# A second scratch that puts a chunk's two fields on the two halves of the partitions, so that the layer's output needs no doubling by a matmul

### Which function is being tuned?

```python
e = stack([tbl_f[ids[:, f]] for f in range(39)], axis=1)      # B x 39 x 16
x0 = xk = e
for W, b in ((w0, b0), (w1, b1), (w2, b2)):                   # W: 39 x K x 128, K = 39, 64, 64
    z = relu(einsum('bhd,bkd,hks->bsd', x0, xk, W) + b)
    if not the last layer:
        xk, direct = z[:, :64], z[:, 64:]                     # 64 fields go on, 64 go out
    else:
        direct = z
logit = sum(concatenate(directs, axis=1), axis=-1)            # B x 256
h = relu(concatenate([logit, dense_ctx], axis=1) @ W_top1 + b_top1)
y = relu(h @ W_top2 + b_top2) @ W_top3
```

### What does the change do?

A second DRAM scratch, `fan_dram`, holds per tile and piece 32 rows: 16 copies of the piece's first four fields, then 16 of its second four. It is filled from the first scratch by five DMAs a tile (`fan_out`), about one tile ahead of the loads. `load_bcast` reads every one of the 32 rows four times, so that a chunk's first field lands on partitions 0-63 and its second on 64-127. The weights are loaded in the same order. ScalarE now writes the 64 rows of xk straight from the accumulator to both halves of the xk bank in two activations, for both layers. `feed_twice` on TensorE, `xk_low_part` on VectorE (the low part that the doubling of layer 0's output needed) and their constants and semaphores are gone.

```diff
+FAN = 32
+FANNED = 16 * PIECES
+        fan_dram = nc.dram_tensor("fan_scratch", [BLOCKS, TILES, PIECES, FAN, PIECE * COLS], fp32)
...
+            def fan_out(i, q):
+
+                for k in range(PIECES):
+                    first, n = piece_of(k)
+                    sp.dma_start(fan(i, q, k, [[PIECE * COLS, FAN // 2], [FAN // 2 * PIECE * COLS, 2], [1, n * COLS]]),
+                                 source(i, first, q, [[0, FAN // 2], [PIECE * COLS, 2], [1, n * COLS]]))\
+                        .then_inc(fanned, 16)
...
             def load_bcast(i, q, k):
 
-                first = first_field(k)
-                n = min(PIECE, FIELDS - first - PIECE)
-                pairs = x0_bcast[:, k * PIECE:k * PIECE + n, :].rearrange("p c n -> p (c n)")
-                sp.dma_start(pairs, source(i, first, q, [[0, HALF], [PIECE * COLS, 2], [1, n * COLS]]))\
+                _, n = piece_of(k)
+                fields = x0_bcast[:, k * PIECE:k * PIECE + n, :].rearrange("p c n -> p (c n)")
+                sp.dma_start(fields, fan(i, q, k, [[PIECE * COLS, FAN], [0, P // FAN], [1, n * COLS]]))\
                     .then_inc(bcast_loaded[k], 16)
...
                     for k in range(PIECES):
 
                         sp.wait_ge(product_ready, number(i, second[(k + 1) * PIECE // GROUP - 1]) + 1)
-                        load_bcast(*((i, q + 1) if q < TILES - 1 else (i + 1, 0)), k)
+                        to = (i, q + 1) if q < TILES - 1 else (i + 1, 0)
+                        if k == 0:
+                            load_alone(*to)
+                            sp.wait_ge(fanned, FANNED * (TILES * i + q + 2))
+                        load_bcast(*to, k)
+                    if not (last and q >= 2):
+                        fan_out(*((i, q + 2) if q < 2 else (i + 1, q - 2)))
...
                 act.wait_ge(product_used, contracted)
-                if layer == 0:
-                    nc.scalar.activation(xk_parts[0:HALF, :], z_of(q)[0:HALF, :], ACT.Relu,
-                                         bias=bias[layer][0:HALF, :])
-                to = xk[1][0:HALF, :] if layer == 0 else xk_once[HALF:P, :]
-                nc.scalar.activation(to, z_of(q)[0:HALF, :], ACT.Relu,
-                                     bias=bias[layer][0:HALF, :]).then_inc(xk_once_ready[layer + 1], 1)
+                for half in range(2):
+                    last = nc.scalar.activation(xk[layer + 1][half * HALF:(half + 1) * HALF, :], z_of(q)[0:HALF, :],
+                                                ACT.Relu, bias=bias[layer][0:HALF, :])
+                last.then_inc(xk_ready[layer + 1], 1)
...
-            def xk_low_part(layer, tile):
-
-                dve.wait_ge(xk_once_ready[layer], tile + 1)
-                nc.vector.tensor_tensor(xk_parts[HALF:P, :], xk[layer][0:HALF, :],
-                                        xk_parts[0:HALF, :].bitcast(fp32), ALU.subtract)\
-                    .then_inc(xk1_parts_ready, 1)
...
-            def feed_twice(layer, tile):
-
-                if layer == 1:
-                    pe.wait_ge(xk1_parts_ready, tile + 1)
-                    last = nc.tensor.matmul(xk[1][:, :], twice_parts[:, :], xk_parts[:, :], start=True, stop=True)
-                else:
-                    pe.wait_ge(xk_once_ready[2], tile + 1)
-                    last = nc.tensor.matmul(xk[2][:, :], twice[:, :], xk_once[:, :], start=True, stop=True)
-                last.then_inc(xk_ready[layer], 1)
```

More of the change, by code:

```diff
@@ L59 @@
 EVAC_AFTER = 3
-XK_LOW_AT = 6
 CONTEXT = 16
@@ L277, in build @@
         xk = [None, ps("xk1", [P, COLS]), ps("xk2", [P, COLS])]
[L278 to L281, removed]
         wt1_ctx = sb("wt1_ctx", [P, HID1])
@@ L314, in build @@
         x0t_stored = sem("x0t_stored")
+        fanned = sem("fanned")
         pair_loaded = sem("pair_loaded")
@@ L325, in build @@
         z_evac = [sem(f"z{l}_evac") for l in range(3)]
-        xk_once_ready = [None, sem("xk1_once_ready"), sem("xk2_once_ready")]
-        xk1_parts_ready = sem("xk1_parts_ready")
         xk_ready = [None, sem("xk1_ready"), sem("xk2_ready")]
         w_twin_loaded = sem("w_twin_loaded")
-        twice_loaded = sem("twice_loaded")
         summed_10 = sem("summed_10")
@@ L337, in build, with source @@
         y_stored = sem("y_stored")
+        def source(i, row, q, dims):
+            at = x0t_dram[i, q, row, :]
+            return bass.AP(at.tensor, at.offset, dims)
         block = ctx.enter_context(nc.Block())
@@ L344, in _ @@
             sp.dma_start(ident[:], t["ident"]).then_inc(ident_loaded, 16)
-            sp.dma_start(twice[:], t["twice"]).then_inc(twice_loaded, 16)
-            sp.dma_start(logit_10[:], t["twice_parts"]).then_inc(twice_loaded, 16)
             def store_x0t(i, pairs_used=None):
@@ L360, in store_x0t @@
                 sp.wait_ge(x0t_stored, STORES * (i + 1))
-            def source(i, row, q, dims):
-                at = x0t_dram[i, q, row, :]
-                return bass.AP(at.tensor, at.offset, dims)
             def load_pair(i, q):
@@ L372, in load_pair, with piece_of, fan, load_alone @@
                     .then_inc(pair_loaded, 16)
+            def piece_of(k):
+                first = first_field(k)
+                return first, min(PIECE, FIELDS - first - PIECE)
+            def fan(i, q, k, dims):
+                at = fan_dram[i, q, k, 0, :]
+                return bass.AP(at.tensor, at.offset, dims)
+            def fan_out(i, q):
[4 more added lines that the diff above has]
+                        .then_inc(fanned, 16)
+            def load_alone(i, q):
+                sp.dma_start(x0_bcast[:, TWIN, :], source(i, ALONE, q, [[0, P], [1, COLS]])).then_inc(bcast_loaded[0], 16)
             def load_bcast(i, q, k):
-                first = first_field(k)
-                n = min(PIECE, FIELDS - first - PIECE)
-                pairs = x0_bcast[:, k * PIECE:k * PIECE + n, :].rearrange("p c n -> p (c n)")
-                sp.dma_start(pairs, source(i, first, q, [[0, HALF], [PIECE * COLS, 2], [1, n * COLS]]))\
+                _, n = piece_of(k)
+                fields = x0_bcast[:, k * PIECE:k * PIECE + n, :].rearrange("p c n -> p (c n)")
+                sp.dma_start(fields, fan(i, q, k, [[PIECE * COLS, FAN], [0, P // FAN], [1, n * COLS]]))\
                     .then_inc(bcast_loaded[k], 16)
-                if n < PIECE:
-                    sp.dma_start(x0_bcast[:, TWIN, :], source(i, ALONE, q, [[0, P], [1, COLS]]))\
-                        .then_inc(bcast_loaded[k], 16)
             store_x0t(0)
             load_pair(0, 0)
+            fan_out(0, 0)
             sp.wait_ge(w_made, 1)
             sp.wait_ge(w_twin_loaded, 16 * 2)
+            load_alone(0, 0)
+            sp.wait_ge(fanned, FANNED)
             for k in range(PIECES):
                 load_bcast(0, 0, k)
+            fan_out(0, 1)
             sp.wait_ge(product_ready, START_GROUPS)
@@ L446, in low_part @@
                     .then_inc(lo_ready[ON_POOL], 1)
-            nc.gpsimd.memset(xk_once[0:HALF, :], 0.0)
             nc.gpsimd.memset(wt1_ctx[:, :], 0.0)
@@ L518, in _ @@
                         n = min(PIECE, FIELDS - first)
-                        act.dma_start(w[j:P:2, k * PIECE:k * PIECE + n, :], by_field[:, first:first + n, :])\
+                        act.dma_start(w[j * HALF:(j + 1) * HALF, k * PIECE:k * PIECE + n, :],
+                                      by_field[:, first:first + n, :])\
                             .then_inc(cin_w_loaded, 16)
-                act.dma_start(w[1:P:2, TWIN, :], by_field[:, ALONE, :]).then_inc(cin_w_loaded, 16)
+                act.dma_start(w[HALF:P, TWIN, :], by_field[:, ALONE, :]).then_inc(cin_w_loaded, 16)
             for l in range(3):
@@ L553, in _ @@
                 at = place[layer, TWIN]
-                act.dma_start(w_hi[1:P:2, at, :].bitcast(fp32), w_lo[1:P:2, at, :].bitcast(fp32))\
+                act.dma_start(w_hi[HALF:P, at, :].bitcast(fp32), w_lo[HALF:P, at, :].bitcast(fp32))\
                     .then_inc(w_twin_loaded, 16)
@@ L707, in _ @@
             dve.wait_ge(cin_w_loaded, 16 * (2 * BANDS + 2 + 2 * (2 * PIECES + 1)))
-            nc.vector.tensor_add(w0_sum, w0_sum, w0_swapped).then_inc(w0_summed, 1)
-            dve.wait_ge(twice_loaded, 16 * 2)
-            nc.vector.tensor_copy(twice_parts[:], logit_10[:])
+            for c in range(PAIR_CHUNKS):
+                last = nc.vector.tensor_add(w0_sum[:, c, :], w0_sum[:, c, :], w0_swapped[:, c, :])
+            last.then_inc(w0_summed, 1)
             dve.wait_ge(w0_diag_loaded, 16)
@@ L750, in low_part, with make @@
                     .then_inc(lo_ready[ON_VECTOR], 1)
-            def xk_low_part(layer, tile):
-                dve.wait_ge(xk_once_ready[layer], tile + 1)
-                nc.vector.tensor_tensor(xk_parts[HALF:P, :], xk[layer][0:HALF, :],
-                                        xk_parts[0:HALF, :].bitcast(fp32), ALU.subtract)\
-                    .then_inc(xk1_parts_ready, 1)
```

(20 more changed lines are left out.)

### What did one profiled run look like?

The page is one execution under the profiler, slowest core; times in us unless marked ns, Lnnn a source line. Parts: engine busy times, 40 slices in busy tenths (PEclk is TensorE's granted clock), DMA queues, the critical chain, the costliest instruction groups (busy, mean ns, idle before and its releaser), DMA issues.

```text
span 2500.2 us, 31925 instructions
## 1 busy us (share of the span) xinstructions
PE 2412.0 (96%) x8832; PEld 1593.4 (64%) x8832; DVE 2282.4 (91%) x2074; ACT 1321.8 (53%) x1568; POOL 2137.7 (85%) x1303
## 2 busy tenths in 40 slices
PE   0799999999999999999999999999999999999998
PEld 0466666666666666666666666666666666666665
DVE  1699899898989989899898989989899898989986
ACT  1355555555555555555555555555555555555543
POOL 6899899898989989899898989989899898987654
PEclk9999999999999999999999999999999999999999
DMA  3745655554645636655555645635555555645631
GB/s 96 250 154 217 221 184 184 207 202 182 235 152 204 231 136 220 220 180 188 205 203 183 235 152 204 231 134 221 217 184 187 208 199 184 235 149 205 229 127 73
DMA packets 119943, 476.77 MB, mean 191 GB/s; under 512 B 22997, under 2 KB 55398, under 8 KB 79659
## 3 DMA queue, kind: packets, MB, share of 16 engines
q1 hardware_dynamic: 90784, 466.64, 50.3%
q0 software_dynamic: 19968, 5.15, 2.0%
q10 hardware_dynamic: 9163, 4.64, 0.7%
HBM read 468.55 MB, written 7.74 MB: 190 GB/s over the span
## 4 chain that ended last, share of the span: by engine, by line
PE 93%; POOL 4%; issue 1%; DVE 1%; DMA 1%; ACT 0%; POOLq 0%; DVEq 0%
PE z_bank L892 36%; PE z_bank L905 17%; PE z_bank L868 17%; PE z_bank L907 16%; POOL gathered_x L436 3%; PE xk L860 2%; PE side L924 2%; PE side L932 1%; POOL product_lo L444 1%; PE side L850 1%; PE xk L857 1%; DVE products L741 1%; DMA x_bcast<-x0t_scratch 0%; PE side L939 0%; DMA ids_all<-in_ids 0%
## 5 line engine op out<-in xcount | busy, mean ns | idle before, releaser
L444 POOL TENSOR_TENSOR product_lo<-products,product_hi 128x1024 fp32r<-128x1024 f32 (+1 forms) x640 | 1523.5, 2396 | 197.1 <-ACT product_hi L581 184.0
L741 DVE TENSOR_TENSOR products<-xk,x_bcast 128x1024 f32<-128x1024 f32 x1024 | 1210.2, 1216 | 15.5 <-PE xk L860 7.6
L581 ACT CAST product_hi<-products 128x1024 fp32r<-128x1024 f32 (+1 forms) x640 | 672.1, 1050 | 762.0 <-DVE products L741 742.2
L892 PE MATMUL z_bank<-products,w_whole 128*128 128x512 f32 (+1 forms) x2176 | 1026.7, 594 | 3.0 <-DVE products L741 3.0
L905 PE MATMUL z_bank<-product_hi,w_hi 128*128 128x512 f32 (+1 forms) x1920 | 826.9, 442 | 18.1 <-ACT product_hi L581 18.1
L436 POOL DMA_INDIRECT gathered_x<-in_tbl,ids_now x624 | 608.2, 975 | 143.6 <-issue 127.8
L868 PE MATMUL z_bank<-product_lo,w_hi 128*128 128x512 f32 (+1 forms) x1920 | 726.1, 459 | 0.3
L907 PE MATMUL z_bank<-product_hi,w_lo 128*128 128x512 f32 (+1 forms) x1792 | 702.9, 392 | 0.0
L892 PEld LDWEIGHTS z_bank<-products,w_whole 128*128 128x128 f32 (+1 forms) x2176 | 407.4, 189 | 309.9 <-issue 263.8
L868 PEld LDWEIGHTS z_bank<-product_lo,w_hi 128*128 128x128 f32 (+1 forms) x1920 | 360.7, 189 | 208.8 <-issue 152.6
L905 PEld LDWEIGHTS z_bank<-product_hi,w_hi 128*128 128x128 f32 (+1 forms) x1920 | 361.7, 188 | 147.2 <-issue 65.3
(11 more groups left out here) (41 smaller groups left out, 698.3 us busy)
## 6 DMA issues: line engine op xcount, KB each, us to landing
x_bcast<-x0t_scratch SPq DMA_DIRECT2D x256, 1024.0 KB, 5.7
x_pair<-x0t_scratch SPq DMA_DIRECT2D x64, 1638.0 KB
x_bcast<-x0t_scratch SPq DMA_DIRECT2D x64, 768.0 KB, 4.8
x_bcast<-x0t_scratch SPq DMA_DIRECT2D x64, 256.0 KB, 4.7
x_stack<-x0t_scratch SPq DMA_DIRECT2D x64, 234.0 KB
gathered_x<-in_tbl,ids_now POOLq DMA_INDIRECT x624, 3.5
x0t_scratch<-x0t SPq DMA_DIRECT2D x16, 256.0 KB
x0t_scratch<-x0t SPq DMA_DIRECT2D x16, 160.0 KB
```

Of the source, the lines that this page charges most:

```text
L444: nc.gpsimd.tensor_tensor(product_lo[0:r, at, 0:group.n, :], product_of(i, group, group.c, group.n), product_hi[0:r, at, 0:group.n, :].bit ...
L581: nc.scalar.copy(product_hi[0:r, at, 0:group.n, :], product_of(i, group, group.c, group.n))\
L741: last = nc.vector.tensor_tensor(product_of(i, group, c, n), a.unsqueeze(1).broadcast_to([r, n, COLS]), b, ALU.mult)
L892: last = nc.tensor.matmul(z_now, w_whole[0:r, place[which, c], :], product_of(i, group, c, 1)[:, 0, :], start=(c == 0), stop=(ends and lat ...
```

### How long did it take before?

| What | Before |
|---|---|
| Time, median of 3 | 2503.79 us |
| Time of the profiled execution | 2502.06 us |
| Span of the profiled execution | 2500.2 us |
| TensorE (PE) matmul busy | 2412.0 us (96%) |
| VectorE (DVE) busy | 2282.4 us (91%) |
| ScalarE (ACT) busy | 1321.8 us (53%) |
| GpSimd (POOL) busy | 2137.7 us (85%) |
| Chain that ended last, PE's share | 93% |
| Mean granted clock of TensorE | 0.998 of full speed |
| DMA: bytes, mean rate | 476.77 MB, 191 GB/s |

### Faster or slower?

Run time went down by 0.91%.

The changed kernel took 2482.79 us (median of 4 runs, 2478.79 to 2485.98) where the kernel before took 2503.77 us: a ratio of 0.9909, 95% interval 0.9898 to 0.9921. That is 21 us less, about a third of the 68 us net that were forecast.

What follows compares the result with a forecast made beforehand. TensorE was taken to bound the kernel, busy for all 1200 us from 1200 to 2400 us. From 2503.8 us, 70 us came off for its two matmuls a tile and 2 us were added at the start: 2436 us, range 2422 to 2454.

Steps and rivals of the forecast that it cites:

- What leaves TensorE: Two doubling matmuls a tile, layers 1 and 2: 0.24 and 0.86 us, together 1.10 us a tile, 70 us in 64 tiles.
- what leaves TensorE comes off the end, as far as the others keep up: From 1200 to 2400 us TensorE is busy for all 1200, so its saving of 70 us shortens the kernel.
- Which its own saving just pays: Ahead of layer 2, VectorE waits about 0.7 us longer for layer 1's other half; its lost 684 ns operation pays that.
- GpSimd's own load: From 1200 to 2400 us GpSimd was read as having 168 us free; no added wait for it was counted.
- The rival that was named: Fan copies and new scratch reads contend, broadcast pieces land late, VectorE waits 2 us a tile: 2562 us; slower, chance 0.07.
- VectorE's load: VectorE loses an operation of 684 ns a tile, 44 us in all, and should still keep ahead.
- The start: At the kernel's start, 2 us more were allowed for the first fan.

### Why was the prediction wrong?

The forecast was 2436 us, from 70 us less on TensorE and 2 us more at the start; 2482.8 us were measured.

Four words are needed. A block (128 samples) has four tiles. A period is the time from one layer 0 on TensorE to the next, so that a block has four of them, 0 to 3. Low parts are the low halves of products that are contracted in two parts; GpSimd makes most of them, after ScalarE has made the high part of each. Gathers are the indirect DMAs that GpSimd issues between low parts, to fetch embeddings for later blocks.

- **What leaves TensorE was right.** The two doubling matmuls of a tile were put at 0.24 + 0.86 = 1.10 us, from starts and not from their busy time (69.0 + 25.4 = 94.4 us in all). In the one period of a block in which no other engine stood close behind, TensorE's time fell from 41.50 to 40.30 us. The Trainium skill, page "Perfetto Trace Analysis", section "Identifying the Most-Contended Engine", says that matmul busy time is not a good measure of how near a kernel is to its limit, because matmuls are pipelined. The trace agrees: rows with 94.4 us of busy time took 1.10 us a tile from start to start, 70 us in 64 tiles.
- **The step that failed is "what leaves TensorE comes off the end, as far as the others keep up", with GpSimd written off as 168 us free of 1200.** That is a mean over whole blocks. Layer 2 has five low parts in a row on GpSimd in every tile, and they can only start when layer 1's output is there. What counts is how long the fifth is ready before TensorE wants it, and that was 2.4, 0.7, 0.2 and 0.1 us in the four periods of a block of the kernel before. A gain of 1.1 us a tile fits only into the first. The rest becomes a wait: the time in which TensorE's matmuls stood still for a low part rose from under 0.4 us to 25.4 us, and each pass that waited ran some 0.1 us longer besides (0.73 us, where it had taken 0.63). A block gained 1.8 us instead of 4.4 us. **This is the main cause of the measured outcome**: in two of four periods layer 2's low parts, not TensorE, set the pace. The 2.6 us that are missing in each of 16 blocks are, as an estimate, 42 of the 47 us by which the forecast was missed.
- **What makes the low parts late is GpSimd's queue for one half, and what feeds it for the other.** With 8 of the 20 gathers of tiles 2 and 3 left out a block fell from 148.3 to 147.7 us, and with the other 12 moved behind the low parts of the other layers to 147.1 us. In the next-to-last block, which has no gathers in these tiles, it took 146.9 us. So at most 1.4 of the 2.6 us are the gathers. The other 1.2 us are lost without any: there GpSimd waits for ScalarE's high parts (13.7 and 10.5 us in periods 2 and 3, 0.9 us twice within the row of five), and TensorE still waits up to 0.2 us for the fifth low part.
- **"Which its own saving just pays" was wrong too.** The prediction saw that layer 1's other half would come about 0.7 us later, behind ScalarE's added activation, and set this off against an operation of 684 ns that VectorE loses. But the delay stands ahead of layer 2, on the way to the low parts: from ScalarE's start of xk to VectorE's first product of layer 2 it took 2.3 and 2.1 us in periods 2 and 3 before, and 2.7 us in both after. These 0.4 and 0.6 us are about what is missing in these periods without gathers; no run took the added activation back alone, so it is argued and not shown that this delay is the rest.
- **GpSimd's own load was under-read.** In period 2 of the kernel before GpSimd was busy for 32.9 of 35.6 us (23.0 us of low parts, 9.8 us of gathers), 2.3 us went into gaps of 0.16 to 0.30 us around gathers, in which it waited for nothing that the profile shows, and only 0.4 us were a wait for ScalarE. The same section of the Trainium skill holds occupancy to be a fair measure of how near GpSimd is to its limit. Here the page of the profile showed 85% of the span, a mean over periods that are full and others that are not; in period 2 it was 92%, and all but 0.4 us of the rest went into those gaps.
- **The rival that was named, the fan's DMAs and the reads of the new scratch, was not what happened.** The DMA share rose to 0.64, not 0.7, and with all fans after the first block left out it fell to 0.55 while a block stayed at 148.4 us. The broadcast loads do land later, 7.4 us after their issue instead of 5.7, but VectorE's waits for them are 13 us in the whole kernel, not 2 us a tile.
- **VectorE's load was right in its size.** Its operation of 685 ns a tile is gone, it waits somewhat longer for layer 1's other half (110.2 us before, 124.9 us after), and TensorE's idle time ahead of the products that it makes is 6.9 us in the whole kernel.
- **The start was under-sized.** 2 us were allowed; the second layer 0 began 6.8 us later. Of that 1.5 us is the first layer 0, which began between 73.6 and 78.3 us in kernels whose code up to there is all but the same. The other 5.3 us come with the load of tile 1's pair, which SyncE issued 6.4 us later, behind the first broadcast loads, which wait for the first fan, and behind the second fan; ScalarE waited 10.0 us for it, where it had waited 1.5. With that pair issued ahead of the second fan, 2.7 us came back; the other 2.6 us were not taken apart.

### What carries over to other kernels?

Before counting a saving on the engine that is busy all the time, read for each engine that feeds it how long its result lies ready before it is used, in every different tile of the loop, and cap the saving by that reserve. Here 1.1 us a tile capped by 2.4, 0.7, 0.2 and 0.1 us gave 2.1 us a block, and 1.8 us were measured; the rule was found after the result and is tried on this one case. It takes the feeding engine's own times as they are, so ask too whether the change makes its input later, as here by 0.4 to 0.6 us. Free time in a mean over a stretch doesn't tell it: with 8 gathers left out GpSimd stood idle for 4.7 us ahead of a row of low parts and was still late at its end. And look where fillers like gathers are queued on an in-order engine. Within the row of low parts they delayed its end, and with all 20 kept out of such rows, and five of them just ahead, a block grew from 148.3 to 149.9 us.

### What did the runs show of the hardware?

The broadcast loads took 7.4 us from issue to landing, where they had taken 5.7. The 80 MB of DMA traffic that were added (556.36 MB against 476.77 MB, a share of 0.64 instead of 0.54) are not the reason: with the fans left out after the first block the share was 0.55, and the loads took 7.5 us. So the longer landing came with the reads of the new scratch; what in them makes it longer was not tested.

VectorE's add of two 128x512 tiles in SBUF took 1896 ns on the mean before and 2123 ns after at one place of the loop, and 692 and 691 ns at another. The traces show the difference: 43 of the 48 adds at the first place ran beside one of GpSimd's low parts, which also reads two tiles in SBUF, and all of them, in both kernels, ended 0.55 to 0.56 us after that low part had ended. The five others took 0.68 to 0.69 us. None of the 48 at the second place met a low part. With the gathers of tiles 2 and 3 kept out of layer 2's row of low parts, 14 of these did, and took 1.07 to 1.09 us. The Trainium skill, page "SBUF — State Buffer", section "Who interferes with whom", says that such an operation with both inputs in SBUF contends with GpSimd's reads; the trace agrees.
